# Non-local attention: the lone last weighted-sum step joins the group before it, and small TensorE jobs move in front of groups

## The diff under test

Only the constants that place work between the tiles change. The last weighted-sum step (10) is issued together with steps 8 and 9, after tile 5 of the next block. The copy of the sums stands after tile 5, the normalization after tile 11, the transposes back and the addition of x after tile 17, the projection after tile 23 with ScalarE's parts after tiles 23 to 26, and the row of maxima with its copy after tile 29. No instruction is added, removed or resized.

```diff
         STEPS = -(-MT // 3)
-        STEPS_AFTER = {11: (0, 1), 17: (2, 3), 23: (4, 5), 29: (6, 7), MT + 3: (8, 9), MT + 7: (10,)}
+        STEPS_AFTER = {11: (0, 1), 17: (2, 3), 23: (4, 5), 29: (6, 7), MT + 5: (8, 9, 10)}
         AFTER_LAST_SUM = 4
-        AFTER_COPY = 9
-        AFTER_OUT, AFTER_NORM, AFTER_BACK, AFTER_ADD = 11, 12, 14, 15
+        AFTER_COPY = 5
+        AFTER_OUT, AFTER_NORM, AFTER_BACK, AFTER_ADD = 11, 11, 17, 17
         AFTER_G, AFTER_G_BIAS = 20, 21
-        AFTER_PROJ, AFTER_HI = 24, (25, 26, 27, 28)
+        AFTER_PROJ, AFTER_HI = 23, (23, 24, 25, 26)
         SLOTS = 4 * CHUNKS
         LEAD = 8
-        AFTER_NMAX, AFTER_ROW, AFTER_ROW_COPY = SLOTS - 1 - LEAD, 27, 27
+        AFTER_NMAX, AFTER_ROW, AFTER_ROW_COPY = SLOTS - 1 - LEAD, 29, 29
```

## What the kernel has to compute

```python
def _L1_conv_ref(x, Wg, bg, Wt, bt, Wp, bp, Ww, bw):   # x (16, 64, 64, 64)
    g_x = _proj(x, Wg, bg).transpose(0, 2, 1)            # 4096 x 32
    theta_x = _proj(x, Wt, bt).transpose(0, 2, 1)        # 4096 x 32
    phi_x = _proj(x, Wp, bp)                             # 32 x 4096
    f = jnp.einsum('bnd,bdm->bnm', theta_x, phi_x)       # 4096 x 4096
    f_div_C = jax.nn.softmax(f, axis=-1)
    y = jnp.einsum('bnm,bmd->bnd', f_div_C, g_x)
    y = y.transpose(0, 2, 1).reshape(b, 32, h, w)
    W_y = jnp.einsum('od,bdhw->bohw', Ww, y) + bw[None, :, None, None]
    return W_y + x
```

## Where the time went without the edit

| what | value |
|---|---|
| median of 3 executions | 705.32 us (705.14 to 705.91) |
| profiled execution, time | 706.16 us |
| profiled execution, span of the slowest core | 704.2 us |
| spans of the 8 cores | 700.7 to 704.2 us |
| busy in the span | PE 636.4 us (90%), DVE 502.4 us (71%), POOL 480.3 us (68%), ACT 359.7 us (51%) |
| chain that ended last, by engine | PE 59%, ACT 10%, DVE 7%, issue 4%, POOL 3% |
| one block, 440.40 to 470.60 us: busy of 30.2 us | PE 29.53, POOL 26.33, DVE 21.99, ACT 17.78 us, granted clock 1.00 |

### One profiled run, no edit

How to read it: one execution, slowest core, us unless ns; L and a number is a source line. 1 busy time by engine, 2 the same in 40 slices (tenths; PEclk the granted TensorE clock), 3 DMA queues, 4 the chain that set the end, 5 groups by cost and what they waited for, 6 DMA issues and landing times.

```text
span 704.2 us, 11218 instructions; the slowest of 8 cores (700.7 to 704.2 us)
## 1 busy us (share of the span) xinstructions
PE 636.4 (90%) x4224; PEld 345.2 (49%) x4224; DVE 502.4 (71%) x789; ACT 359.7 (51%) x656; POOL 480.3 (68%) x249
## 2 busy tenths in 40 slices
PE   3899697867699999999999999999999999999996
PEld 1235353536476554555455554555555555555432
DVE  3378878886888676676667676777777777777553
ACT  2141313027235756575665757565565665656663
POOL 4006555557845897979779797988778887788810
PEclk9999989898567999999999999999999999999999
DMA  8021100000000000000000000000000000000000
GB/s 200 3 70 37 35 2 1 2 1 1 0 1 1 0 9 1 9 0 8 1 8 1 8 9 1 8 1 9 0 8 8 1 8 0 9 8 1 7 8 8
DMA packets 4788, 8.80 MB, mean 12 GB/s; under 512 B 1024, under 2 KB 1408, under 8 KB 4736
## 3 DMA queue, kind: packets, MB, share of 16 engines
q1 hardware_dynamic: 3584, 6.97, 4.2%
q10 hardware_dynamic: 1152, 1.13, 0.7%
HBM read 5.99 MB, written 2.10 MB: 11 GB/s over the span
## 4 chain that ended last, share of the span: by engine, by line
PE 59%; ACT 10%; DVE 7%; issue 4%; POOL 3%; ACTq 0%; POOLq 0%; DVEq 0%
PE ps L819 21%; PE ps L873 17%; PE ps L784 13%; ACT prob L944 5%; POOL acc L486 3%; DVE tmax L992 3%; PE ps L831 2%; PE ps L63 2%; PE ps L840 1%; PE ps L72 1%; ACT ph L927 1%; DVE yn L1032 1%; ACT staged L104 1%; DVE av L378 1%; PE ps L793 1%
## 5 line engine op out<-in xcount | busy, mean ns | idle before, releaser
L992 DVE TENSOR_REDUCE tmax<-ps 128x1 f32<-128x512 f32 x512 | 323.7, 684 | 125.8 <-PE ps L784 122.5
L944 ACT ACTIVATE prob<-ps 128x512 f32<-128x512 f32 x512 | 270.4, 605 | 180.6 <-PE ps L873 178.2
L740 POOL TENSOR_TENSOR sums<-prob 128x1024 f32<-128x1024 f32 x75 | 179.6, 2395 | 62.9 <-ACT prob L944 62.4
L873 PE MATMUL ps<-th,ph 100*128 100x512 f32 x512 | 219.6, 434 | 2.8 <-ACT prob L944 2.8
L784 PE MATMUL ps<-ph,th 96*128 96x512 f32 x512 | 212.7, 420 | 8.6 <-DVE av L378 3.9
L743 POOL TENSOR_TENSOR sums<-sums,prob 128x1024 f32<-128x1024 f32 x75 | 178.0, 2373 | 23.6 <-ACT prob L944 15.6
L819 PE MATMUL ps<-prob,gt 128*32 128x512 f32 x1024 | 170.2, 598 | 2.1 <-DVE sum_last L1006 1.2
L873 PEld LDWEIGHTS ps<-th,ph 100*128 100x128 f32 x512 | 96.9, 191 | 109.2 <-issue 61.9
L822 PE MATMUL ps<-sums,ones 128*32 128x512 f32 x256 | 121.9, 598 | 0.0
L784 PEld LDWEIGHTS ps<-ph,th 96*128 96x128 f32 x512 | 101.5, 199 | 28.9 <-issue 7.9
L486 POOL TENSOR_TENSOR acc<-acc,av 128x512 f32<-128x512 f32 x56 | 71.2, 1271 | 12.7 <-DVE av L378 5.4
(11 more groups left out here) (75 smaller groups left out, 463.4 us busy)
## 6 DMA issues: line engine op xcount, KB each, us to landing
xw<-in_x SPq DMA_DIRECT2D x16, 297.0 KB, 4.9
out_dram<-osb SPq DMA_DIRECT2D x16, 128.0 KB, 2.2
headsum_sel<-in_headsum_sel ACTq DMA_DIRECT2D x1, 544.0 KB, 10.1
weights<-in_weights ACTq DMA_DIRECT2D x1, 256.0 KB, 3.5
w_proj<-in_w_proj ACTq DMA_DIRECT2D x1, 128.0 KB, 9.4
ident<-in_ident ACTq DMA_DIRECT2D x1, 64.0 KB, 10.7
bias_g<-in_bias_g ACTq DMA_DIRECT2D x1, 64.0 KB, 10.8
w_out<-in_w_out ACTq DMA_DIRECT2D x1, 32.5 KB, 10.3
```

Of the source, the lines that this page charges most:

```text
L740: nc.gpsimd.tensor_tensor(sums[:, d], a, b, ALU.add).then_inc(four_added, 1)
L873: nc.tensor.matmul(ps[:, n % SCORE_BANKS, :], ph[j][0:KR + ROWS, t * P:(t + 1) * P], th[j][0:KR + ROWS, cols], start=True, stop=True).then ...
L944: nc.scalar.activation(prob[:, prob_slot(g, t), :], ps[:, (MT * g + t) % SCORE_BANKS, :], ACT.Exp).then_inc(exp_done, 1)
L992: nc.vector.tensor_reduce(tmax[:, m % 2, k % 4, k // 4:k // 4 + 1], ps[:, ring_bank("slot", n), :], AX_X, ALU.max).then_inc(max_free, 1)
```

## Measured

Slower: a run takes 3.7% more time than it did.

The changed kernel takes 731.85 us (729.39 to 733.19, 4 runs), against 705.25 us before (705.14 to 705.91): the ratio is 1.0371, 95% interval [1.0343, 1.0399]. It is 3.7% slower. Executions in which the cores of one die showed a lower clock are left out of all times here (one of 780.57 us with the copy late, one of 753.61 us of the kernel before).

The account below looks back on a forecast made before the run. TensorE was taken as the bound: 705.3 us less 5.1 (join), 6.8 (normalization wait) and 3 (switches), plus 2.3 (last-sum wait), gave 692.7 us. With small waits on exponentials the forecast was 693.5 us, range 688 to 701 us.

Parts of the forecast that it names:

- TensorE bounds the stretch: Where the change acts, TensorE is busy 29.53 us of a 30.2 us block; only time taken from its own sequence counts.
- Joining the lone step: Step 10 joined to steps 8 and 9 needs neither entry nor exit: 0.34 us saved, 15 times, 5.1 us.
- The wait of the transposes for the normalization: Transposes back wait 14 times; with the normalization at tile 11 this should vanish, saving 6.8 us.
- the 3 us for switches: Transposes, row of maxima and projection each lose a switch ahead of a group: 0.1 us each, some 30 times.
- The term that was mis-sized: Projection standing ahead of a group: one switch between matmul kinds fewer, estimated at 0.1 us saved each time.
- 0.15 us of wait for a block: At step 10, TensorE arrives near 468.2 us, VectorE's last sum ends near 468.4 us; 2.3 us lost in all.
- The way to the other side: Last sum over a microsecond late holds TensorE in the joined group 1.2 us, 15 times: about 708 us; slower, chance 0.08.
- the prediction's sum: Whole-kernel total of savings and added wait: 705.3 - 5.1 - 6.8 - 3 + 2.3 = 692.7 us.

## Looking back

### Why the prediction was wrong

The main cause of the measured outcome: the joined group takes away the weighted matmuls ahead of tile 5, so the exponential of tile 5 is done earlier, so GpSimd begins the next block's first addition 0.2 us ahead of VectorE's last sum instead of 0.44 us behind it (before: the sum from 468.80 us, the addition from 469.24 us). The two do not run side by side: the sum takes 2.70 us instead of 0.68 us, and TensorE stands 1.96 us in the middle of the joined group, 14 times, 27.4 us in all. With GpSimd made to wait for that sum and nothing else altered, the changed kernel took 690.4 us in place of 731.9 us; with the sum moved up by one maximum, 688.3 us.

The Trainium skill, "SBUF — State Buffer", section "SBUF: two separate sides", says that a VectorE instruction with two SBUF inputs and a GpSimd instruction that reads SBUF lock each other out for a whole instruction, whichever starts first. By that rule, the traces agree in both orders. The sum's 0.68 us became 2.70 us when GpSimd was first, and GpSimd's 2.38 us became 2.50 to 2.60 us when the sum was first. Each time the later one ended 0.13 to 0.15 us sooner than it would have, had it begun only at the end of the first.

The addition of x, with one input in PSUM and one in SBUF, was not held: it took 0.67 us while a GpSimd addition ran (464.77 us beside 464.49 us in the changed kernel), and that addition kept its 2.38 us.

Point by point:

- TensorE bounds the stretch, and a switch less is time less: right. Joining the lone step was put at 0.34 us for a block. With the step joined and the sum moved up, and nothing else, the blocks without a collision took 28.95 us instead of 29.31 us.
- The wait of the transposes for the normalization, 6.8 us, vanishes: right but for 0.8 us in the last block, where it stands before and after. Its worth with the 3 us for switches was put at some 10 us, and the normalization, transposes, projection and row of maxima moved alone gave 3.4 us. In the blocks without projection they gave 0.65 us each, about as counted. The term that was mis-sized is the projection: it was counted as 0.1 us gained, and from the slot ahead of it to what follows it cost 0.3 us more in each of seven blocks, since in front of the group its weights wait for a bank that VectorE frees. Some 3 us more went in the last blocks, on the slowest core at a lower clock.
- The last sum should cost TensorE 0.15 us of wait for a block: this is the step that failed. It placed the start of the sum about rightly (its turn came 0.81 us after GpSimd's last addition) but took it to last 0.68 us, as in a trace in which GpSimd was idle when it started. It asked when VectorE would be free, and not what GpSimd would start in the meantime, although the joined group plainly makes GpSimd's next inputs ready sooner. 0.15 us of wait was 1.96 us. A sign was in the trace before: GpSimd's addition that began 0.44 us behind the sum took 2.47 us, the one after it 2.37 us.
- The way to the other side was named, a last sum over a microsecond late holding TensorE inside the joined group, at 708 us and with a chance of 8%. It is what happened, with another cause than the one given (VectorE or GpSimd behind), and larger: 1.96 us and not 1.2 us for a block, and TensorE's clock on top.
- The clock was not in the sum at all. From 240 to 700 us, where the kernel before shows 1.00 throughout, six stretches of 10 us on the slowest core of the changed kernel have a mean clock of 0.50 to 0.85, between the full 2.4 GHz and half of it. The blocks there took up to 4.7 us more than their neighbours of the same kind (34.7 against 30.0 us). A core with a mean clock of 0.955 had a span of 720.2 us, the slowest, at 0.941, 731.3 us: at least 11 us of the 26.6 us, since the first of the two had falls of its own. With the collision gone the clock was 1.00 from 240 to 680 us on all cores.
- The earlier copy of the sums, after tile 5 and not 9, had no term in the sum, and it was worth something: with the copy alone put back to tile 9, undisturbed blocks of the changed kernel took 30.4 us in place of 30.0 us, and the output projection waited for its bank again.

An estimate from the block distances closes the account for the slowest core: the collision cost 2.15 us in each of 14 blocks (33.1 against 30.9 us, and 30.0 against 27.8 us with the sum moved up), 30 us. The falls of the clock cost 14 us, by which five blocks were longer than undisturbed ones of their kind. What the change is worth without either, 17 us, goes off. That gives 27 us, and the spans stand 27.1 us apart.

The moved jobs did not slow the kernel. With the step joined and neither the small jobs nor the copy moved, it took 753.1 us, 21 us more than the changed kernel.

Without the collision the change is worth 15 us (GpSimd made to wait, 690.4 us) to 17 us (the sum moved up, 688.3 us), against 12.6 us in the prediction's sum. That both times lie in its range is partly luck: the small jobs gave less than counted and the copy, which was not counted, made up for it. Of the 1.49 us that a block without projection gains with the sum moved up (29.31 to 27.82 us), joining gave 0.36 us alone and the small jobs 0.65 us alone; going by the late copy, some 0.4 us of the other 0.48 us belongs to the copy. It has not been moved alone in the kernel before, and why its place decides whether the bank is free stays open.

### What to carry to other kernels

- When work on TensorE is reordered, list what each other engine can then start earlier, and check it against every VectorE instruction with two SBUF inputs that the critical path waits for. A duration read in a trace holds only for the neighbours it had there.
- If two engines' instructions must not meet, order them with a semaphore on the one that has slack. Shifting one by a slot works only while neither waits for the other: if the short one waits for the long engine, the long engine's next instruction gets in first, as it did here in seven blocks of seven.
- A wait of 2 to 3 us on a TensorE that is nearly full may cost more than itself, through the clock behind it: here some 14 us, by the estimate above, on top of 27.4 us of waiting.

### What the runs showed of the hardware

- The time for which VectorE is locked out counts as its busy time, not as a wait: the last sum reads 2.70 us and the list of waits names GpSimd as its releaser once, in block 14, where nothing collides. The sign is a duration that varies for one shape. The answer on the line of the last sum in the changed kernel (durations min/median/max in ns):

```profile
L1006 DVE TENSOR_TENSOR sum_last<-sums x16: 691/2695/2702, 246.1 to 722.7; 128x512 f32<-128x512 f32 x16
```

against this line of the kernel before:

```profile
L1006 DVE TENSOR_TENSOR sum_last<-sums x16: 680/682/692, 247.2 to 695.7; 128x512 f32<-128x512 f32 x16
```

- The instruction that comes second ends at a fixed distance from the end of the first, wherever it began. VectorE's sum ended 0.55 us after GpSimd's addition when it had begun 0.20 us behind it (2.70 us long), and 0.56 us when 0.08 us behind it (2.82 us long). GpSimd's addition ended 2.22 to 2.23 us after the sum when it had begun 0.44, 0.39 or 0.31 us behind it (2.47, 2.52 and 2.60 us long).
- The clock fell after some of the 2 us waits and not after others, in the same program. Stretches of the slowest core of the changed kernel (length, PE busy and count, granted clock, DMA share, GB/s):

```profile
440.00:450.00 10.00, 8.07 (x51) 1.00 0.00 0
450.00:460.00 10.00, 10.00 (x38) 0.50 0.00 0
460.00:470.00 10.00, 10.00 (x60) 0.99 0.07 15
```

The spans of two cores that ran the same program stand 11 us apart for it:

```profile
core 3: 720.2 us, clock 0.955
core 4: 731.3 us, clock 0.941
```
